# The last combine folded into the second expert stage of a graph and mixture network

## Chip, cores and metric

The program runs on one core of a Trainium2 chip. The metric is device microseconds of one execution; the kernel before takes 6694.47 us (median of 3 runs, 6690.37 to 6696.04).

## What is computed

6250 node rows of 256 numbers pass four residual layers: attention over 106250 edges, a mixture of 8 experts with the best two per node, two graph convolutions, and a second mixture with the best one per node. Only the last layer is touched:

```python
idx = jnp.argmax(probs, axis=-1)
pos = (jnp.cumsum(one_hot, axis=0) * one_hot).sum(-1).astype(jnp.int32) - 1
kept = pos < C                                  # C = ceil(1.25 * 6250 / 8)
buf = zeros((E, C, D)).at[idx, pos_safe].set(x, mode='drop')
ybuf = relu(buf @ w1 + b1) @ w2 + b2            # per expert, 256 -> 1024 -> 256
y = nan_to_num(ybuf[idx, pos_g] * (prb * kept)[:, None], nan=0.0, posinf=10000.0, neginf=-10000.0)
x = x + y                                       # the input of the mixture is layernorm(x)
```

## The kernel before

Nodes lie in 50 tiles of 128 rows (TL; 49 are in use). The stages run one after another, with a barrier of all engines between them; in a stage each engine has a stream of its own, and the engines meet at semaphores. The order of the work is the order of the code in each stream.

**prepare** (L1243) ranks and scatters the edges for some 900 us. At its start SP also fills the DRAM table `slots` with zeros (L1311).

**second_mixture_route** (L1793) finishes the convolution in `m.x`. When `m.x` is ready, SP stores it to the DRAM table `kept_x` (L1822), and after it loads all first weights and half of the second weights of the experts into `m.big` (`load_ahead`, L2038). Meanwhile the other engines compute the gate, and `route` (L821) gives each row a slot (`out.scatter`), a weight (`out.weight`, 0 for a row over the capacity) and the place of its result (`out.gather`), and each tile of slots its expert. Rows over the capacity go to spare slots from `DUMP` on. Then `stage_rows` (L925) normalizes one tile at a time on VectorE into one of four buffers `xs` (L930, with the slots copied at L933), and `scatter_rows` (L946) has GpSimd write its rows to their slots in DRAM by an indirect DMA (L950), 49 times.

**experts** (L968, its second use, names `eb_`) takes 56 tiles of 128 slots, two buffers of each kind. For tile t TensorE turns the input (`turn`, L1042), multiplies by the first weights (`up`, L1052, 16 products of 128x128) and, one tile behind, by the second (`down`, L1061, 8 products 256 wide). ScalarE copies the expert's first weights (`bring`, L1095) and applies bias and relu (L1105). VectorE copies the turned input out of PSUM (`take`, L1140) and adds the second bias (`result`, L1151); before each it reads the tile's expert number from memory (L1133). SP loads the input of tile t when tile t - 2 has been turned (L1027). ScalarE issues the store of each result tile to the DRAM table `results` (L1091). One stretch of TensorE's stream is turn(t+1), up(t), down(t-1). The second half of the second weights is loaded in this stage (L1023), and TensorE waits for it before the first `down`.

**last_combine** (L1888) reloads `kept_x` (L1634, L1635); GpSimd gathers each node tile's result rows from `results` (50 indirect DMAs, L1189); VectorE weights, clamps and adds five tiles at a time (L1929 to L1939); SP stores ten tiles at a time into `out` (L1909 to L1912).

Of the kernel before, what the change touches and what calls it, by code (L numbers as in the profile page):

```python
# [32 lines left out]
E = 8  # L33
# [755 lines left out]
DUMP = MT1 * P  # L789
assert DUMP + NB * P <= SLOTS  # L790
XS = 4
ZT = 10
assert TL % ZT == 0
CT = 5
# [127 lines left out]
    nc.tensor.matmul(r.ps_tot[:], m.ones_f[:], both, start=True, stop=True).then_inc(s_prefix, 1)  # L922


def stage_rows(nc, dve, src, mean, rstd, xs, idx, out, topk, s_xs, s_sent):  # L925

    v = nc.vector

    def tile(t, s):
        v.tensor_scalar(xs[s][:], src[:, bass.ds(t * D, D)], mean[:, bass.ds(t, 1)], rstd[:, bass.ds(t, 1)],  # L930
                        ALU.subtract, ALU.mult)
# [311 lines left out]
def prepare(nc, m, a):  # L1243

    with ExitStack() as stack:
# [11 lines left out]
        zeros = cx.sb("zeros", [P, D])  # L1257
# [42 lines left out]
        @block.sync  # L1300
        def _(sp):
            sp.wait_ge(s_zero, 1)
            for t, v in ((src, a["src"]), (dst, a["dst"])):
                sp.dma_start(t[:, 0:EC], v[0:EC * P].rearrange("(p c) -> p c", p=P)).then_inc(s_edges, 16)
                sp.dma_start(t[0:ER, EC:EC + 1], v[EC * P:EDGES].rearrange("(p c) -> p c", c=1)).then_inc(s_edges, 16)
            sp.wait_ge(s_empty, 1)
            for lst, size in ((m.list_a, CUT_A), (m.list_b, CUT_B)):
                sp.dma_start(lst.rearrange("(p c) t -> p c t", p=P), empty[:, 0:size.NTW, :]).then_inc(s_filled, 16)
            sp.wait_ge(s_edges, 64)
            load_nodes(sp, m.x[:], a["x"], s_x)  # L1310
            sp.dma_start(m.slots.rearrange("(t p) d -> p t d", p=P),  # L1311
                         zeros[:].unsqueeze(1).to_broadcast([P, SLOTS // P, D])).then_inc(s_clear, 16)
# [5 lines left out]
            sp.wait_ge(s_clear, 16)  # L1318

        @block.gpsimd  # L1320
        def _(pool):
# [75 lines left out]
        def _(dve):  # L1397
# [4 lines left out]
            v.memset(zeros[:], 0.0)  # L1402
# [388 lines left out]
def second_mixture_route(nc, m, a, experts_w):  # L1791

    with ExitStack() as stack:  # L1793
# [10 lines left out]
        xs = [cx.sb(f"xs{s}", [P, D]) for s in range(XS)]  # L1804
# [10 lines left out]
        @block.sync  # L1815
        def _(sp):
            sp.dma_start(w[:], a["gate"].rearrange("(c p) e -> p c e", p=P)).then_inc(s_w, 16)
            sp.dma_start(bias[:], row_of(a["gate_b"])).then_inc(s_w, 16)
            sp.dma_start(gbias[:], row_of(a["gb2"])).then_inc(s_w, 16)
            sp.dma_start(slope[:], row_of(a["slope"])).then_inc(s_w, 16)  # L1820
            sp.wait_ge(s_x, 1)
            sp.dma_start(m.kept_x, m.x[:]).then_inc(s_keep, 16)  # L1822

            load_ahead(sp, m, experts_w, s_ahead)
            sp.wait_ge(s_keep, 16)
# [21 lines left out]
        def _(dve):  # L1847
# [37 lines left out]
            stage_rows(nc, dve, m.x, cx.mean, cx.rstd, xs, idx, m.out1, 1, s_xs, s_sent)  # L1885


def last_combine(nc, m, a):  # L1888

    with ExitStack() as stack:  # L1890
        cx = Ctx(nc, stack, "lc", Arena(m.big, 0, BIG))
        c = combine_memory(cx, 1)
        y = cx.sb("y", [P, CT, D])
        clamped = cx.sb("clamped", [P, CT, D])
        is_num = cx.sb("is_num", [P, CT, D])
        finite = cx.sb("finite", [P, CT, D], I32)
        s_first, s_rest = cx.sem("x_first"), cx.sem("x_rest")
        s_done, s_out, s_ch, s_copy = (cx.sem(n) for n in ("done", "out", "ch", "copy"))
        block = stack.enter_context(nc.Block())

        @block.sync
        def _(sp):
            load_kept(sp, m, s_first, s_rest)
            tiles = m.x[:].rearrange("p (t d) -> p t d", d=D)
            out = a["out"][0:(NB - 1) * P, :].rearrange("(t p) d -> p t d", p=P)
            groups = (NB - 1) // GT
            with sp.Fori(0, groups) as i:
                sp.wait_ge(s_done, i + 1)
                sp.dma_start(out[:, bass.ds(i * GT, GT), :], tiles[:, bass.ds(i * GT, GT), :]).then_inc(s_out, 16)  # L1909
            sp.wait_ge(s_done, TL // GT)  # L1910
            sp.dma_start(out[:, groups * GT:NB - 1, :], tiles[:, groups * GT:NB - 1, :]).then_inc(s_out, 16)
            sp.dma_start(a["out"][(NB - 1) * P:N, :], tiles[0:LAST, NB - 1, :]).then_inc(s_out, 16)  # L1912
            sp.wait_ge(s_out, (groups + 2) * 16)

        @block.gpsimd
        def _(pool):
            gather_results(pool, c, 1, m.out1, m.results)

        @block.vector
        def _(dve):  # L1920
            v = nc.vector
            ch = Chain(dve, s_ch)

            def group(i):
                for s in range(2):
                    dve.wait_ge(c.s_in[s], (i + 1) * (16 * CT))  # L1926
                    t = i * (2 * CT) + s * CT
                    weight = m.out1.weight[0][:, bass.ds(t, CT)].unsqueeze(2).to_broadcast([P, CT, D])
                    ch.link(v.tensor_tensor(y[:], c.rows[s][:, 0, :, :], weight, ALU.mult))  # L1929

                    ch.step(v.tensor_scalar(clamped[:], y[:], -10000.0, 10000.0, ALU.max, ALU.min))  # L1931
                    ch.step(v.tensor_scalar(finite[:], y[:], 0.0, 0.0, ALU.mult, ALU.is_equal))  # L1932
                    ch.link(v.tensor_tensor(is_num[:], y[:], y[:], ALU.is_equal))  # L1933
                    ch.link(v.tensor_tensor(clamped[:], clamped[:], is_num[:], ALU.mult))  # L1934
                    dve.sem_inc(c.s_used[s], 1)  # L1935
                    v.copy_predicated(clamped[:], finite[:], y[:]).then_inc(s_copy, 1)  # L1936
                    dve.wait_ge(s_copy, i * 2 + (s + 1))
                    xt = m.x[:, bass.ds(t * D, CT * D)]
                    ch.link(v.tensor_tensor(xt, xt, clamped[:].rearrange("p t d -> p (t d)"), ALU.add))  # L1939
                dve.sem_inc(s_done, 1)  # L1940

            dve.wait_ge(s_first, 16)
            ch.at(0, 2 * 6)
            group(0)
            ch.end(1)
            dve.wait_ge(s_rest, 16)
            with dve.Fori(1, TL // GT) as i:  # L1947
                ch.at(i - 1, 2 * 6)
                group(i)
            ch.end(TL // GT - 1)  # L1950


class Names:
# [12 lines left out]
def program(nc, a):  # L1966
    with ExitStack() as stack:
# [8 lines left out]
        m.slots = dram("slots", (SLOTS, D))  # L1976
        m.results = dram("results", (SLOTS, D))
        m.kept_x = dram("kept_x", (P, TL * D))
        m.etab_a = cx.sb("etab_a", [1, CUT_A.NSUP], I32)
        m.etab_b = cx.sb("etab_b", [1, CUT_B.NSUP], I32)  # L1980
        m.a1n = cx.sb("a1n", [P, TL])
# [34 lines left out]
        with ExitStack() as held:  # L2016
# [87 lines left out]
```

## Time and profile before

| what | us |
|---|---|
| median of the runs | 6694.47 |
| the profiled execution: time | 6697.78 |
| its span | 6696.1 |
| expert stage, first to last DVE instruction | 6143.23 to 6567.87 |
| last_combine, first issue to the end of the span | 6570.74 to 6696.1 |

Of the span TensorE is busy 74%, VectorE 51%, GpSimd 63%, ScalarE 23%. A timeline line reads: start, duration, engine, line, operation, out<-in, count; in brackets the idle time of the engine before it and what ended that. SPq and ACTq are DMA issues. PEld is TensorE's weight load, which runs ahead of its matmuls. A line of the windows view gives, for a stretch, the busy time of each engine, the granted TensorE clock (1.00 is 2.4 GHz, 0.50 is 1.2 GHz), the busy share of the DMA engines and GB/s.

### The profile page before, as it was taken

The page shows a single profiled execution, that of the slowest core. Times are in us where ns is not written, and L with a number is a line of the kernel's source. Part 1 is how long each engine was busy: PE and PEld are TensorE (multiplying, and loading weights), DVE is VectorE, ACT ScalarE, POOL GpSimd, SP SyncE. Part 2 cuts the span into 40 slices and gives each one's busy share as a digit, 9 for nine tenths or more (in the row PEclk, how much of TensorE's full clock was granted, in tenths as well). Part 3 has the DMA queues.
Part 4 walks back from the last instruction along what each step waited for, and adds up shares of the span by engine and source line. Part 5 has one row for each costly group of instructions (what it writes and reads, how often), then busy time and mean ns, then how long its engine had stood idle before and what let it go on. Part 6 is the DMA issues. An engine that isn't in the chain of part 4 may idle for free. (4 is left out here: it accounts for less than half of the span.)

```text
span 6696.1 us, 110169 instructions
## 1 busy us (share of the span) xinstructions
PE 4954.8 (74%) x22818; PEld 3366.2 (50%) x22819; DVE 3428.6 (51%) x10700; ACT 1568.6 (23%) x3647; POOL 4251.5 (63%) x4380
## 2 busy tenths in 40 slices
PE   5688977777777433999946887777787887733992
PEld 3453336666666333999943333333433333323992
DVE  7687666666666661111145555554555555463115
ACT  0005654444444212555510000000000000001551
POOL 5777627777777556777765777777377777702003
PEclk7768989999999756999976666666766666655996
DMA  4100014444444632111133333334333333442113
GB/s 148 37 1 1 1 43 107 106 106 106 105 106 105 87 111 97 37 37 37 37 130 105 104 105 105 105 105 100 100 105 105 105 105 105 101 127 79 36 36 124
DMA packets 309052, 569.16 MB, mean 85 GB/s; under 512 B 99544, under 2 KB 204338, under 8 KB 307520
## 3 DMA queue, kind: packets, MB, share of 16 engines
q0 software_dynamic: 189424, 409.56, 24.3%
q1 hardware_dynamic: 96048, 136.12, 6.0%
q10 hardware_dynamic: 23328, 21.24, 0.9%
q14 instruction: 230, 1.88, 0.1%
q8 instruction: 22, 0.36, 0.0%
HBM read 469.64 MB, written 96.96 MB: 85 GB/s over the span
## 5 line engine op out<-in xcount | busy, mean ns | idle before, releaser
L519 POOL DMA_INDIRECT all_big<-table,all_big x2784 | 2676.5, 961 | 1121.6 <-issue 845.7
L747 PE MATMUL conv_ps_o<-all_big 128*128 128x256 f32 x3520 | 1774.0, 615 | 468.0 <-DMA all_big<-table,all_big 219.9
L747 PEld LDWEIGHTS conv_ps_o<-all_big 128*128 128x128 f32 x3520 | 794.5, 277 | 1446.9 <-DVE all_big L758 1128.1
L767 DVE TENSOR_TENSOR all_big<-all_big,conv_ps_o 128x256 f32 x1760 | 741.4, 421 | 1090.4 <-PE conv_ps_o L747 977.1
L193 POOL DMA_INDIRECT list_b<-first_place_b x831 | 811.7, 977 | 304.9 <-issue 261.7
L193 POOL DMA_INDIRECT list_a<-all_big x449 | 453.9, 1011 | 185.6 <-issue 140.7
L589 PE MATMUL att_ps_o<-all_big 128*128 128x256 f32 x2048 | 528.7, 405 | 35.6 <-DVE all_denom L643 34.3
L758 DVE TENSOR_SCALAR all_big<-all_lane_row,all_big 128x128 f32<-128x128 f32 x1760 | 526.7, 299 | 14.3 <-issue 14.2
L1189 POOL DMA_INDIRECT all_big<-results,all_out_gather x150 | 161.3, 1075 | 523.8 <-PEq L1890 437.9
L603 PE MATMUL att_ps_a<-all_ident_h,all_big 128*128 128x128 bf16 x1024 | 232.2, 227 | 291.7 <-DMA all_big<-table,all_big 262.2
L589 PEld LDWEIGHTS att_ps_o<-all_big 128*128 128x128 f32 x2048 | 399.7, 206 | 88.5 <-DVE all_denom L643 36.6
L1052 PE MATMUL ea_ps_h<-ea_xT,ea_own 128*128 128x128 f32 x3392 | 398.9, 276 | 0.0
L605 PE MATMUL att_ps_a<-all_ident,all_big 128*128 128x128 f32 x2048 | 398.1, 318 | 0.0
L1052 PEld LDWEIGHTS ea_ps_h<-ea_xT,ea_own 128*128 128x128 f32 x3392 | 390.2, 193 | 0.1
L1363 PE MATMUL pre_moved<-all_big 128*128 128x512 f16 x1528 | 362.3, 379 | 36.6 <-ACT all_big L1387 36.6
L1061 PE MATMUL ea_ps_y<-all_big,ea_hT 128*128 x1696 | 383.4, 379 | 0.0
L605 PEld LDWEIGHTS att_ps_a<-all_ident,all_big 128*128 128x128 f32 x2048 | 332.2, 204 | 13.7
L1151 DVE TENSOR_TENSOR ea_y<-ea_ps_y,ea_b 128x256 f32<-128x256 f32 x106 | 45.0, 425 | 567.3 <-PE ea_ps_y L1061 567.3
L1061 PEld LDWEIGHTS ea_ps_y<-all_big,ea_hT 128*128 128x128 f32 x1696 | 314.2, 190 | 38.4
L1105 ACT ACTIVATE ea_hT<-ea_ps_h,ea_b 128x128 f32<-128x128 f32 x848 | 241.5, 368 | 336.9 <-PE ea_ps_h L1052 329.1
L1387 ACT ACTIVATE all_big<-all_big,pre_value 128x128 f16<-128x128 f16 x764 | 264.8, 394 | 132.4 <-PE pre_moved L1363 96.8
L461 ACT ACTIVATE all_big<-pa_ps_t 128x512 f32<-128x512 f32 x25 | 14.9, 597 | 1170.5 <-PE pa_ps_t L433 1170.5
(301 smaller groups left out, 6352.3 us busy)
## 6 DMA issues: line engine op xcount, KB each, us to landing
all_big<-table,all_big POOLq DMA_INDIRECT x2784, 2.8
slots<-all_big SPq DMA_DIRECT2D x1, 13568.0 KB
ea_x<-slots SPq DMA_DIRECT2D x106, 128.0 KB
results<-ea_y ACTq DMA_DIRECT2D x106, 128.0 KB
list_b<-first_place_b POOLq DMA_INDIRECT x831, 2.2
table<-all_big SPq DMA_DIRECT2D x50, 256.0 KB
all_big<-in_e0w SPq DMA_DIRECT2D x1, 8192.0 KB
all_big<-in_e0w SPq DMA_DIRECT2D x2, 4096.0 KB, 16.9
```

Source lines behind the costliest of these rows:

```text
L193: pool.indirect_dma_start(out=records, out_offset=bass.IndirectOffsetOnAxis(ap=place[0:lanes, c, 0:1], axis=0), in_=place[0:lanes, c, 1:3] ...
L519: pool.indirect_dma_start(out=rows[s][:, j, :], out_offset=None, in_=table, in_offset=bass.IndirectOffsetOnAxis(ap=records[:, u * G + j, 0 ...
L589: ins = nc.tensor.matmul(ps_o[p][:], prob[p][:, j * P:(j + 1) * P], rows[s][:, j, 0:D], start=j == 0, stop=j == G - 1)
L605: ins = nc.tensor.matmul(ps_a2[p][:, cols], a2, m.ident[:], start=False, stop=True)
L747: ins = nc.tensor.matmul(ps_o[p][:], onehot[p][:, j, :], rows[s][:, j, :], start=j == 0, stop=j == G - 1)
L758: v.tensor_scalar(onehot[s % 2][:, 0, :], m.lane_row[:], key[:, bass.ds(u, 1)], None, ALU.is_equal)\
L767: v.tensor_tensor(acc, acc, ps_o[s % 2][:], ALU.add).then_inc(s_acc, 1)
L1052: ins = nc.tensor.matmul(ps_h[p][:, c * P:(c + 1) * P], own[p][:, at:at + P], xT[p][:, d * P:(d + 1) * P], start=d == 0, stop=d == DC - 1)
L1061: ins = nc.tensor.matmul(ps_y[p][:], hT[p][:, c * P:(c + 1) * P], w2[:, bass.ds(e * (HC * D) + c * D, D)], start=c == 0, stop=c == HC - 1)
L1105: nc.scalar.activation(hT[p][:, c * P:(c + 1) * P], ps_h[p][:, c * P:(c + 1) * P], func, bias=b1[:, bass.ds(e * HC + c, 1)]).then_inc(s_h, 1)
L1363: ins = nc.tensor.matmul(moved[h][:, at:end], held[p][h][:], to[p][:, at:end], start=first, stop=last)
L1387: ins = nc.scalar.activation(held[p][h][:], hot[p][:], ACT.Copy, scale=value[h][:, bass.ds(n, 1)])
```

## The change

`last_combine` goes, and with it `kept_x` and `results` for this layer. The slot table for the second mixture is a new one, `wide`, with rows of 260 numbers: the normalized row, its weight, its node number, its standard deviation (variance by 1/sd) and its mean. It is filled at the start of the program with rows of zeros and the node number 6250. `stage_rows` copies the four numbers beside each row. The residual input is stored to `out` itself. The new `last_experts` is `experts` with four input buffers; VectorE rebuilds the node's row from the normalized one, weights, clamps and adds, and GpSimd scatters the tile into `out` by node number; numbers over 6249 are skipped.

```diff
@@ prepare @@
-                         zeros[:].unsqueeze(1).to_broadcast([P, SLOTS // P, D])).then_inc(s_clear, 16)
+                         blank[:, 0:D].unsqueeze(1).to_broadcast([P, SLOTS // P, D])).then_inc(s_clear, 16)
+            sp.dma_start(m.wide.rearrange("(t p) d -> p t d", p=P)[:, 0:MT1, :],
+                         blank[:].unsqueeze(1).to_broadcast([P, MT1, WIDE])).then_inc(s_clear, 16)
...
@@ stage_rows @@
+        if extra is not None:
+            v.tensor_copy(xs[s][:, D:WIDE], extra[:, bass.ds(t, 1), :].rearrange("p a f -> p (a f)"))
...
@@ second_mixture_route @@
-            sp.dma_start(m.kept_x, m.x[:]).then_inc(s_keep, 16)
+            kept = m.x[:].rearrange("p (t d) -> p t d", d=D)
+            sp.dma_start(a["out"][0:(NB - 1) * P, :].rearrange("(t p) d -> p t d", p=P), kept[:, 0:NB - 1, :]).then_inc(s_keep, 16)
+            sp.dma_start(a["out"][(NB - 1) * P:N, :], kept[0:LAST, NB - 1, :]).then_inc(s_keep, 16)
...
-            scatter_rows(pool, m.slots, xs, idx, 1, s_xs, s_sent, s_pass)
+            scatter_rows(pool, m.wide, xs, idx, 1, s_xs, s_sent, s_pass)
...
+            ch.step(v.tensor_copy(extra[:, :, 0], m.out1.weight[0][:]))
+            ch.step(v.tensor_scalar(extra[:, :, 1], m.dump[:], float(DUMP), None, ALU.subtract))
+            ch.step(v.tensor_tensor(extra[:, :, 2], cx.var[:], cx.rstd[:], ALU.mult))
+            ch.link(v.tensor_copy(extra[:, :, 3], cx.mean[:]))
...
+def last_experts(nc, m, a, w, tiles, out):
...
+        @block.sync
...
+            for q in range(4):
+                sp.dma_start(x[q][:], wide[:, q, :]).then_inc(s_in[q], 16)
...
+            with sp.Fori(1, turns) as i:
+                for q in range(4):
+                    sp.wait_ge(s_y, i * 4 + (q - 3))
+                    sp.dma_start(x[q][:], wide[:, i * 4 + q, :]).then_inc(s_in[q], 16)
...
+        @block.gpsimd
+            for t in range(tiles):
+                pool.wait_ge(s_y, t + 1)
+                pool.sem_inc(s_pass, 1)
+                pool.indirect_dma_start(
+                    out=a["out"], out_offset=bass.IndirectOffsetOnAxis(ap=to[t % 2][:, 0:1], axis=0),
+                    in_=y[t % 2][:], in_offset=None, bounds_check=N - 1, oob_is_err=False).then_inc(s_out[t % 2], 16)
...
+            def result(t, q, sent):
+                p = q % 2
+                e = expert(t)
+                wait(dve, s_down, t + 1)
+                v.tensor_tensor(raw[:], ps_y[p][:], b2[:, bass.ds(e * D, D)], ALU.add).then_inc(s_raw, 1)
+                dve.wait_ge(s_raw, t + 1)
+                ch.link(v.tensor_scalar(gated[:], raw[:], x[q][:, D:D + 1], None, ALU.mult))
+                ch.step(v.tensor_scalar(clamped[:], gated[:], -10000.0, 10000.0, ALU.max, ALU.min))
+                ch.step(v.tensor_scalar(finite[:], gated[:], 0.0, 0.0, ALU.mult, ALU.is_equal))
+                ch.link(v.tensor_tensor(is_num[:], gated[:], gated[:], ALU.is_equal))
+                ch.step(v.tensor_scalar(node[:], x[q][:, 0:D], x[q][:, D + 2:D + 3], x[q][:, D + 3:D + 4], ALU.mult, ALU.add))
+                ch.link(v.tensor_tensor(clamped[:], clamped[:], is_num[:], ALU.mult))
+                wait(dve, s_out[p], sent)
+                v.tensor_copy(to[p][:], x[q][:, D + 1:D + 2])
+                v.copy_predicated(clamped[:], finite[:], gated[:]).then_inc(s_copy, 1)
+                dve.wait_ge(s_copy, t + 1)
+                v.tensor_tensor(y[p][:], node[:], clamped[:], ALU.add).then_inc(s_y, 1)
+
+            def body(i, first, last):
+                for q in range(4):
+                    t = i * 4 + q
+                    if not (last and q == 3):
+                        take(t + 1, (q + 1) % 2)
+                    if not (first and q == 0):
+                        result(t - 1, (q - 1) % 4, (i * 2 + ((q - 1) // 2)) * 16)
...
@@ program @@
-        experts(nc, m, "eb", second, MT1, ACT.Relu, m.out1, None)
-        with ExitStack() as held:
-            m.x = Ctx(nc, held, "third").sb("x", [P, TL * D])
-            last_combine(nc, m, a)
+        last_experts(nc, m, a, second, MT1, m.out1)
```

The rest of `last_experts` (TensorE, ScalarE, `take`) is as in `experts`, except that ScalarE issues no stores and that `down(t)` waits for the bias addition of tile t - 2 (`s_raw`).

On VectorE, one tile in the expert loop before: the turned input, the tile's expert number, one addition that writes `eb_y`.

```order
L172 REGISTER_ALU x2
L1140 COPY eb_xT<-eb_ps_x 128x256
L1133 ISA
L1133 TENSOR_LOAD all_out_expert
L1133 ISA x2
L172 ISA
L1151 ISA
L1151 TENSOR_TENSOR eb_y<-eb_ps_y,eb_b 128x256
```

The same place after the change (`result` of one tile in the last, unrolled turn of the loop, and the next `take`):

```order
L2076 TENSOR_TENSOR eb_raw<-eb_ps_y,eb_b 128x256
L2078 TENSOR_SCALAR eb_gated<-eb_raw,eb_x 128x256
L2079 TENSOR_SCALAR eb_clamped<-eb_gated 128x256
L2080 TENSOR_SCALAR eb_finite<-eb_gated 128x256
L2081 TENSOR_TENSOR eb_is_num<-eb_gated 128x256
L2082 TENSOR_SCALAR eb_node<-eb_x 128x256
L2083 TENSOR_TENSOR eb_clamped<-eb_clamped,eb_is_num 128x256
L2085 CAST eb_to<-eb_x 128x1
L2086 COPY_PREDICATED eb_clamped<-eb_finite,eb_gated 128x256
L2088 TENSOR_TENSOR eb_y<-eb_node,eb_clamped 128x256
L2067 COPY eb_xT<-eb_ps_x 128x256
```

One instruction per result became ten, and the next tile's `take` stands behind them.

On SP, the loads of the expert stage before (`eb_b` is the second bias, `in_e1w` the second weights):

```order
L1021 DMA eb_x<-slots 128x256 x2
L1022 DMA eb_b<-in_e1b 128x2048
L1023 DMA all_big<-in_e1w 128x32x256
L1025 UNCONDITIONAL_BRANCH
L1025 ISA
L1028 ISA
L1028 DMA eb_x<-slots 128x256
```

And after:

```order
L1946 DMA eb_x<-wide 128x260 x4
L1947 DMA eb_b<-in_e1b 128x2048
L1948 DMA all_big<-in_e1w 128x32x256
L1950 UNCONDITIONAL_BRANCH
L1950 ISA
L1953 ISA
L1953 DMA eb_x<-wide 128x260
```

Four tiles instead of two now stand ahead of the bias and the 4 MB of weights, and the loads in the loop are 1040 bytes a row and wait for `s_y` instead of for the turn.

## Rows read from the trace of the kernel before

**Rows 1.** Windows view, the expert stage from its third tile on.
```profile
6170.00:6556.00 386.00, 386.00 (x2660) 361.28 (x2659) 45.02 (x106) 218.42 (x480) 0.00 (x0) 1.00 0.11 35
```

**Rows 2.** Timeline, one tile of the expert stage.
```profile
6179.57 0.35 PEld L1042 LDWEIGHTS eb_ps_x<-all_ident,eb_x 128*128 128x128 f32 x2
...
6180.21 0.42 DVE L1151 TENSOR_TENSOR eb_y<-eb_ps_y,eb_b 128x256 f32<-128x256 f32 x1 [5.88 <-PE eb_ps_y L1061]
...
6181.14 0.42 DVE L1140 COPY eb_xT<-eb_ps_x 128x256 f32<-128x256 f32 x1 [0.50 <-issue]
...
6186.82 0.36 PEld L1042 LDWEIGHTS eb_ps_x<-all_ident,eb_x 128*128 128x128 f32 x2
```

**Rows 3.** Timeline, the last two results and the first gather.
```profile
6564.00 0.42 DVE L1151 TENSOR_TENSOR eb_y<-eb_ps_y,eb_b 128x256 f32<-128x256 f32 x1 [6.60 <-PE eb_ps_y L1061]
...
6567.45 0.42 DVE L1151 TENSOR_TENSOR eb_y<-eb_ps_y,eb_b 128x256 f32<-128x256 f32 x1 [3.03 <-PE eb_ps_y L1061]
...
6571.47 0.98 POOL L1189 DMA_INDIRECT all_big<-results,all_out_gather  x1 [437.88 <-PEq L1890]
```

**Rows 4.** Timeline, the end of last_combine.
```profile
6679.05 0.83 DVE L1931 TENSOR_SCALAR all_big<-all_big 128x1280 f32<-128x1280 f32 x1
...
6683.69 1.57 DVE L1936 COPY_PREDICATED all_big<-all_big 128x1280 f32<-128x1280 int32 x1
6685.41 1.49 DVE L1939 TENSOR_TENSOR third_x<-third_x,all_big 128x1280 f32 x1
...
6687.43 0.43 SPq L1912 DMA_DIRECT2D out<-third_x  x1
```

**Rows 5.** Waits view of SP, last_combine: total, times, longest.
```profile
SPq L1890 <- DMA out<-third_x: 6.4, 1, 6.4
```

**Rows 6.** Timeline, stage_rows and scatter_rows.
```profile
6071.29 1.00 POOL L950 DMA_INDIRECT slots<-rb_xs,all_big  x1 [202.43 <-DVE all_big L933]
...
6074.02 0.41 DVE L930 TENSOR_SCALAR rb_xs<-second_x,all_big 128x256 f32 x1 [2.30 <-DMA slots<-rb_xs,all_big]
...
6105.65 0.41 DVE L930 TENSOR_SCALAR rb_xs<-second_x,all_big 128x256 f32 x1 [0.79 <-DMA slots<-rb_xs,all_big]
```

**Rows 7.** Timeline, one 50-wide step of route.
```profile
6065.49 0.21 DVE L901 TENSOR_TENSOR all_big<-all_big 128x50 f32<-128x50 f32 x1
```

**Rows 8.** Timeline, prepare: end of a VectorE instruction and the DMA it releases.
```profile
200.25 0.23 DVE L1466 TENSOR_SCALAR all_big<-all_big 128x2 f32<-128x2 f32 x1
...
200.65 21.32 SPq L505 DMA_DIRECT2D table<-all_big  x5
```

**Rows 9.** Timeline, start of the expert stage.
```profile
6143.98 1.05 SPq L1021 DMA_DIRECT2D eb_x<-slots  x2
...
6146.35 0.66 PE L1042 MATMUL eb_ps_x<-all_ident,eb_x 128*128 128x128 f32 x2 [0.49 <-DMA eb_x<-slots]
...
6162.52 0.69 PE L1042 MATMUL eb_ps_x<-all_ident,eb_x 128*128 128x128 f32 x2 [9.22 <-DMA eb_x<-slots]
...
6169.09 3.62 PE L1061 MATMUL eb_ps_y<-all_big,eb_hT 128*128 x16
...
6172.33 0.36 PEld L1042 LDWEIGHTS eb_ps_x<-all_ident,eb_x 128*128 128x128 f32 x2
```

**Rows 10.** DMA view: queue, count, KB each, median us from issue to landing.
```profile
all_big<-in_wl SPq DMA_DIRECT2D x1, 256.0 KB, 2.6
...
ea_shift<-in_ln_b SPq DMA_DIRECT2D x1, 8.0 KB, 1.9
```

**Rows 11.** Timeline, a gather beside VectorE's work in last_combine.
```profile
6629.46 2.00 POOL L1189 DMA_INDIRECT all_big<-results,all_out_gather  x1 [0.30 <-issue]
```

**Rows 12.** Windows view, the start of the expert stage.
```profile
6158.00:6160.00 2.00, 0.00 (x0) 0.00 (x0) 0.00 (x0) 0.00 (x0) 0.00 (x0) 0.51 1.09 349
```

**Rows 13.** Windows view, prepare after the clear, and the route stage.
```profile
80.00:100.00 20.00, 16.09 (x103) 8.24 (x101) 18.45 (x33) 0.00 (x0) 15.12 (x17) 0.91 0.02 2
...
6010.00:6020.00 10.00, 10.00 (x51) 10.00 (x50) 3.70 (x14) 2.39 (x4) 0.00 (x0) 0.50 0.00 0
```

More of the change, by code:

```diff
@@ L791 @@
 XS = 4
+WIDE = D + 4
 ZT = 10
@@ L1884, in _ @@
             route(nc, dve, ch, m, r, 1, CAPACITY, MT1, m.out1, s_z, s_ez, s_both, s_prefix)
-            stage_rows(nc, dve, m.x, cx.mean, cx.rstd, xs, idx, m.out1, 1, s_xs, s_sent)
-def last_combine(nc, m, a):
-    with ExitStack() as stack:
[L1891 to L1898, printed above, removed]
+            ch.at(0, 4)
@@ L1899, in last_combine @@
         block = stack.enter_context(nc.Block())
+        wide = m.wide.rearrange("(t p) d -> p t d", p=P)
+        turns = tiles // 4
+        assert turns * 4 == tiles
         @block.sync
         def _(sp):
[L1903 to L1909, printed above, removed]
@@ new lines, in _, with expert, turn, up @@
+        @block.tensor
+        def _(pe):
+            pe.wait_ge(s_b1, 16)
+            nc.tensor.transpose(ps_y[0][:, 0:P], rows_b1[:], m.ident[:]).then_inc(s_tb, 1)
+            def expert(t):
+                return pe.value_load(out.expert[0:1, bass.ds(t, 1)], min_val=0, max_val=E - 1)
+            def turn(i, q):
+                pe.wait_ge(s_in[q], (i + 1) * 16)
+                wait(pe, s_xT, i * 4 + q)
+                for c in range(DC):
+                    ins = nc.tensor.transpose(ps_x[:, c * P:(c + 1) * P], x[q][:, c * P:(c + 1) * P], m.ident[:])
+                ins.then_inc(s_tx, 1)
+            def up(t, p):
+                wait(pe, s_xT, t + 1)
+                wait(pe, s_own, t + 1)
+                wait(pe, s_h, (t - 1) * HC)
+                for c in range(HC):
+                    for d in range(DC):
+                        at = d * H + c * P
+                        ins = nc.tensor.matmul(ps_h[p][:, c * P:(c + 1) * P], own[p][:, at:at + P],
+                                               xT[p][:, d * P:(d + 1) * P], start=d == 0, stop=d == DC - 1)
+                    if c % (HC // 2) == HC // 2 - 1:
+                        ins.then_inc(s_up, 1)
+            def down(t, e, p):
+                wait(pe, s_h, (t + 1) * HC)
+                wait(pe, s_raw, t - 1)
+                for c in range(HC):
+                    ins = nc.tensor.matmul(ps_y[p][:], hT[p][:, c * P:(c + 1) * P],
+                                           w2[:, bass.ds(e * (HC * D) + c * D, D)], start=c == 0, stop=c == HC - 1)
+                ins.then_inc(s_down, 1)
+            def body(i, first, last):
+                for q in range(4):
+                    t, p = i * 4 + q, q % 2
+                    if q < 3:
+                        turn(i, q + 1)
+                    elif not last:
+                        turn(i + 1, 0)
+                    up(t, p)
+                    if first and q == 1:
+                        pe.wait_ge(s_w2, 16)
+                    if not (first and q == 0):
+                        down(t - 1, expert(t - 1), 1 - p)
+            pe.wait_ge(s_set, 1)
+            turn(0, 0)
+            body(0, True, False)
+            with pe.Fori(1, turns - 1) as i:
+                body(i, False, False)
+            body(turns - 1, False, True)
+            down(tiles - 1, expert(tiles - 1), 1)
@@ new lines, in _, with expert, bring, body @@
+        @block.scalar
+        def _(act):
+            def expert(t):
+                return act.value_load(out.expert[0:1, bass.ds(t, 1)], min_val=0, max_val=E - 1)
+            def bring(t, p):
+                at = expert(t) * (DC * H)
+                nc.scalar.activation(own[p][:], w1[:, bass.ds(at, DC * H)], ACT.Copy).then_inc(s_own, 1)
+            def body(i, last):
+                for p in range(2):
+                    t = i * 2 + p
+                    e = expert(t)
+                    wait(act, s_down, t - 1)
+                    for c in range(HC):
+                        if c % (HC // 2) == 0:
+                            act.wait_ge(s_up, t * 2 + (c // (HC // 2) + 1))
+                        nc.scalar.activation(hT[p][:, c * P:(c + 1) * P], ps_h[p][:, c * P:(c + 1) * P], ACT.Relu,
+                                             bias=b1[:, bass.ds(e * HC + c, 1)]).then_inc(s_h, 1)
+                    if not last:
+                        bring(t + 2, p)
+            bring(0, 0)
+            bring(1, 1)
+            act.wait_ge(s_set, 1)
+            body(0, False)
+            with act.Fori(1, tiles // 2 - 1) as i:
+                body(i, False)
+            body(tiles // 2 - 1, True)
@@ L1922, in _ @@
             ch = Chain(dve, s_ch)
[L1924 to L1940, printed above, removed]
@@ new lines, in body @@
+            def body(i, first, last):
+                for q in range(4):
+                    t = i * 4 + q
+                    if not (last and q == 3):
+                        take(t + 1, (q + 1) % 2)
+                    if not (first and q == 0):
+                        result(t - 1, (q - 1) % 4, (i * 2 + ((q - 1) // 2)) * 16)
+            take(0, 0)
+            dve.wait_ge(s_b2, 16)
+            ch.at(0, 3 * LINKS)
+            body(0, True, False)
+            ch.end(1)
+            with dve.Fori(1, turns - 1) as i:
+                ch.at(i - 1, 4 * LINKS)
+                body(i, False, False)
@@ L1953 @@
+            ch.end(turns - 2)
+            ch.at(0, 5 * LINKS)
+            body(turns - 1, False, True)
+            result(tiles - 1, 3, ((turns - 1) * 2 + 1) * 16)
+            ch.end(1)
 class Names:
```

79 lines of the change are left out of this document (59 added, 20 removed).

## The prediction

> **What bounds the kernel now.** I read the windows view of the expert stage first. From its third tile to its end TensorE is busy all of the time, 386 us of 386, at the full clock, and the DMA engines have 11% to do [rows 1]. The timeline says how long a tile takes: from one turn to the next 7.25 us (6179.57 to 6186.82); VectorE starts the tile's one addition 0.64 us behind the turn, and is free again 0.5 us later, apart from the copy of the next turned input [rows 2]. So in this stage TensorE sets the time and VectorE has over 5 us of each tile to spare. Then the reader should see the hand-over: the last result is added at 6567.45 and done at 6567.87, and only 3.6 us later GpSimd issues the first gather [rows 3]. From there to the end TensorE does nothing; VectorE goes through five tiles at a time, and the last store is issued at 6687.43 [rows 4] and waited for, for 6.4 us [rows 5]. The stretch from 6567.87 to the end of the span, 6696.1, is 128.2 us, and nothing hides it.
>
> **The change part by part.** All times are in this execution's span.
>
> *The tail.* What is removed is 128.2 us; what takes its place is the end of the last tile. I price the ten instructions at 128x256. An addition out of PSUM takes 0.42 [rows 2]; one with a scalar per row takes 0.41 [rows 6], and so does `node`. The two immediate forms take 0.83 at 1280 wide [rows 4], so between 0.17 (in proportion) and 0.41; I take 0.25 each. The predicated copy took 0.08 more than an addition of the same width [rows 4], so 0.50. The node number is a copy of one column: less than the 0.21 of a 50-wide one [rows 7], 0.15. The sum is 0.42 + 0.41 + 0.25 + 0.25 + 0.42 + 0.41 + 0.42 + 0.15 + 0.50 + 0.42 = 3.65. Waits between them cost up to 0.15 (from 6685.26 to 6685.41 [rows 4]), and short instructions overlap, so I put the chain C at 3.9, not under 3.4 and not over 5.0 (nine gaps of 0.15).
> Result 54 starts at 6564.00 [rows 3] and ends at 6567.9. Reading the next expert's number costs the 0.5 us that stand before a `take` now [rows 2]. Result 55 starts at 6568.4, later than TensorE would let it (6567.45), and ends at 6572.3. GpSimd's scatter takes 1.00 to issue, and the rows land 1.73 later, by the first scatter of `scatter_rows`, which ended at 6072.29 and released VectorE at 6074.02 [rows 6]: 6575.0. Before, the last store was waited for until 6687.86 + 6.4 = 6694.3 and the span ended 1.8 later; I add the same. End: 6576.8, so -119.3 us.
>
> *The loop, where the price could be taken back.* An input buffer is now reloaded when its tile's result is written, four tiles ahead. TensorE turns that tile at the second turn after the one during which `result` starts: 7.25 - 0.64 = 6.61 us are left for C, SP's reaction and the load [rows 2]. SP reacts 0.17 us after VectorE (200.48 to 200.65 [rows 8]). The load itself: the stage's first one was issued at 6143.98 and used at 6146.35, 2.37 us, with other loads beside it [rows 9]; 8 KB took 1.9 and 256 KB took 2.6 [rows 10]. For 130 KB I take 2.3. Sum 3.9 + 0.17 + 2.3 = 6.4, inside 6.61 by 0.2. Nothing is lost, by a small margin. Were it X over, TensorE would lose X/2 per tile, since one round of result, load, turn, up and down serves every second tile. At the ends, 3.4 + 0.17 + 1.9 = 5.5 loses nothing, and 5.0 + 0.17 + 2.6 = 7.8 loses 0.6 per tile, 30 us over 52 tiles.
> The Trainium skill speaks against the wide rows here: by "DMA: Bandwidth & Descriptors" (How a descriptor splits into AXI transactions) a row that does not start on a 256-byte boundary costs an extra, partly unused access, and rows of 1040 bytes start on one only once in sixteen. No row of this trace shows such a load of 128 rows by SP; by that rule the load would cost a fifth or so more beats, an estimate of 0.1 us more, which leaves half of the margin.
> The next tile's `take` now stands behind C. It is needed at the same turn and finishes at 0.64 + 3.9 + 0.4 = about 5 us of 7.25: hidden, until C passes 5.9. GpSimd's scatter takes 1.0 to 2.0 us (2.00 for a gather beside VectorE's work [rows 11]) of every 7.25, and its buffer is wanted two tiles later: hidden. ScalarE loses its stores; it waits for TensorE anyway: nothing.
>
> *The start of the stage.* TensorE sat idle for 9.2 us until 6162.52, because the input of tile 2 stood behind the weights in the queue [rows 9]. Now tiles 2 and 3 are loaded ahead of them, and up(1) runs while the weights come. Those land 0.27 MB at 349 GB/s [rows 12] = 0.8 us later than now, at about 6163.3. down(0) is next: 3.62 us at full clock [rows 9], about twice that at half. After the idle time the granted clock was down to 0.51 by 6158 to 6160, some 5 us after TensorE stopped at 6153.3 [rows 9, 12]; now it stops a turn and an up later, 7.25 - 3.62 = 3.6 us, at about 6157, and restarts 6 us after. So the next turn comes at between 6166.9 and 6170.5, against 6172.33 [rows 9]. I take the later end, where the clock has fallen, less a little: -2.5 us, with the ends 0 and -5.5.
>
> *The route stage.* Four 50-wide instructions ahead of the first scatter, 0.21 each [rows 7]: +0.9. The copies of four numbers in `stage_rows` lie in VectorE's wait of 0.79 per tile for GpSimd [rows 6], which sets the pace: 0. The store of the residual input in pieces of 1 KB: the DMA engines are idle from 6010 on [rows 13], and the stage goes on to 6135, so even twice its bytes hide: 0.
>
> *The program's start.* The clear of `wide`, 7.45 MB, is 21 us at 349 GB/s [rows 12]. The engines are idle right after the first clear (2% from 80 to 100 us [rows 13]), while TensorE, VectorE and GpSimd work on data in hand; 0, with +0.2 for two more fills.
>
> *Sum.* 6696.1 - 119.3 + 0 - 2.5 + 0.9 + 0.2 = 6575.4 for the span. The profiled execution took 6697.78, 1.7 over its span, and lies 3.3 above the median 6694.47. Against the median this is 6575.4 + 1.7 - 3.3 = 6573.8, say **6574**.
>
> **Rivals.**
> *The load comes late* (C + 0.17 + load over 6.61). For it: the margin is 0.2 us, and C has ten instructions where a stretch of register work on waits is not priced. Against: the durations are upper values, since short instructions overlap. At 7.0 to 7.5 TensorE would stall 0.2 to 0.45 per tile, 10 to 23 us: 6584 to 6597. Chance 0.27.
> *GpSimd becomes the bound, and the kernel is slower.* Its scatter now checks bounds, which no DMA of the trace does. It decides when one costs more than 7.25 us; to eat the gain of 120 us over 54 tiles it must cost 7.25 + 2.2 = 9.5. At 10 us the stage would end 54 x 2.75 = 149 us later: 6574 + 149 = 6723. Against: every indirect DMA here takes 1 to 2 us [rows 6, 11]. Chance 0.02.
> *VectorE becomes the bound* (C over 5.9, so that `take` holds the turn). At 6.5 it costs 0.3 to 0.6 per tile, 16 to 31 us: 6590 to 6605. Only many gaps of over 0.2 us would do it. Chance 0.04.
> That the change does not do what it says is no case: in its order the last stage's instructions are gone from all engines.
>
> **Numbers.** My forecast has 0.67: no stall, 6574, its own bounds 6567 (start -5.5, C 3.4, runs that spread over some 6 us) to 6583 (start 0, a stall under 0.15). The range takes in the first rival and a part of the third: 6565 to 6598. A change counts from 0.2%, 13 us, which is about what runs of this kernel can tell. All cases but the second are faster by far more: faster 0.97, same 0.01, slower 0.02.
>
> **What would show it.** Turns should stay 7.25 us apart, TensorE busy throughout, with no wait for the DMA into `eb_x` after the first tiles; the chain from the bias addition to `eb_y` should take 3.9 us, and the load be used 2.3 us after its issue. The last `eb_y` should be written within 5 us of the last bias addition's start, and one scatter, some 3 us, should stand between it and the end. Turn 3 should come 2 to 6 us earlier against the start of the stage. It is wrong if turns wait for `eb_x` in each tile, if GpSimd is busy for most of a tile, or if the first 6143 us differ by more than 2 us.

## The result, and the profile after

The changed kernel takes **6583.2 us** (median of 4 runs, 6577.0 to 6584.6) against 6693.0 for the kernel before (median of 4, 6690.4 to 6696.0): a ratio of 0.9833, 95% interval 0.9818 to 0.9849. Forecast were 6574, within 6565 to 6598, so the change is faster as told, and 9 us slower than the likeliest case. The profiled execution took 6584.6 us with a span of 6582.9. Of the 9 us, 4.0 are the tail, 1.8 the start of the stage and 1.7 the work ahead of it; most of the rest is that the profiled execution lies 1.4 above the median where the forecast took 3.3 off.

Cut at the same places, the two traces give this account of the span:

| piece | before | after | difference | forecast |
|---|---|---|---|---|
| to the expert stage's first instruction | 6143.23 | 6146.05 | +2.8 | +1.1 |
| from there to the turn of tile 3 | 29.10 | 28.41 | -0.7 | -2.5 |
| turn 3 to turn 55 (turn t is the turn of tile t) | 376.87 | 376.87 | 0.0 | 0 |
| turn 55 to the end of the span | 146.90 | 31.57 | -115.3 | -119.3 |
| span | 6696.1 | 6582.9 | -113.2 | -120.7 |

**The loop.** The windows view from the third tile to the end of the loop (start and end, length, then busy us of PE, PEld, DVE, ACT, POOL, the clock, DMA share and GB/s) answers to [rows 1]:

```profile
6174.00:6550.00 376.00, 376.00 (x2597) 352.06 (x2597) 189.50 (x572) 214.73 (x468) 51.20 (x52) 1.00 0.11 34
```

TensorE is still busy for all of it. VectorE went up from 45 us of 386 to 190 of 376, and GpSimd from nothing to 51, with no effect on it. The timeline of one tile, beside [rows 2]:

```profile
6174.46 0.36 PEld L1978 LDWEIGHTS eb_ps_x<-all_ident,eb_x 128*128 128x128 f32 x2
...
6174.99 0.42 DVE L2076 TENSOR_TENSOR eb_raw<-eb_ps_y,eb_b 128x256 f32<-128x256 f32 x1 [17.59 <-PE eb_ps_y L1997]
...
6178.03 0.42 DVE L2088 TENSOR_TENSOR eb_y<-eb_node,eb_clamped 128x256 f32<-128x256 f32 x1
6178.37 0.42 DVE L2067 COPY eb_xT<-eb_ps_x 128x256 f32<-128x256 f32 x1
6178.62 7.59 SPq L1953 DMA_DIRECT2D eb_x<-wide  x2
6179.36 1.02 POOL L1960 DMA_INDIRECT out<-eb_y,eb_to  x1 [43.18 <-POOLq L1959]
...
6181.71 0.36 PEld L1978 LDWEIGHTS eb_ps_x<-all_ident,eb_x 128*128 128x128 f32 x2
```

One tile is 7.25 us as before. The chain from the bias addition to the written result takes 3.46 us here (6174.99 to 6178.45) and 3.45 to 3.58 over the loop, SP issues the reload 0.17 later, and GpSimd begins its scatter 0.91 later. The DMA view gives the reload's landing:

```profile
eb_x<-wide SPq DMA_DIRECT2D x56, 130.0 KB, 2.1
```

**The start of the stage**, beside [rows 9]. The weights for the first `down` now come last:

```profile
6146.05 0.17 DVE L2056 MEMSET eb_rows_b<- 128x128 f32 x1 [13.23 <-PEq L166]
...
6149.32 0.43 SPq L1948 DMA_DIRECT2D all_big<-in_e1w  x1
...
6168.66 6.18 PE L1997 MATMUL eb_ps_y<-all_big,eb_hT 128*128 x16 [8.15 <-DMA all_big<-in_e1w]
...
6174.68 0.38 PE L1978 MATMUL eb_ps_x<-all_ident,eb_x 128*128 128x128 f32 x2
```

**The end.** The timeline has the last result and the last scatter; behind them the view of line 1907, the end of the stage's block, has what the engines' sequencers (POOLq, SPq and so on in the rows) do there: engine, operation, count, shortest, median and longest ns, first and last start. DRAIN is an instruction that every engine has there:

```profile
6573.25 0.43 DVE L2088 TENSOR_TENSOR eb_y<-eb_node,eb_clamped 128x256 f32<-128x256 f32 x1
6574.55 0.98 POOL L1960 DMA_INDIRECT out<-eb_y,eb_to  x1 [3.10 <-DVE eb_y L2088]
```

```profile
L1907 POOLq EVENT_SEMAPHORE  x2: 17/17/17, 6581.6 to 6581.7; - x2
...
L1907 DVEq DRAIN  x1: 464/464/464, 6573.3 to 6573.3; - x1
L1907 POOLq COMPARE_BRANCH  x1: 38/38/38, 6576.8 to 6576.8; - x1
L1907 POOLq DRAIN  x1: 4628/4628/4628, 6576.9 to 6576.9; - x1
```

GpSimd's wait for its scatters is over at 6576.8. Then it drains, 4.63 us, and only then does the barrier let the program end. The forecast had no such term, though the trace of before has it: its route stage ended so (the same view, line 1793).

```profile
L1793 POOLq DRAIN  x1: 4067/4067/4067, 6138.1 to 6138.1; - x1
...
L1793 POOLq EVENT_SEMAPHORE  x2: 17/17/17, 6142.2 to 6142.3; - x2
```

In the last stage of before (line 1890) the drain began with five gathers still to come, took longer, and cost nothing, since SP was waiting for the last store until 6694.3 [rows 4, 5]:

```profile
L1890 POOLq DRAIN  x1: 11602/11602/11602, 6666.7 to 6666.7; - x1
```

### The profile page after: what moved, and what is told of

It is laid out like the page before. It is cut to its first block and busy times, and to the rows that moved or that the text cites. A ratio compares the mean times of both kernels' runs of the same rounds, so it can differ in the third digit from the quotient of the medians.

```text
span 6582.9 us, 110313 instructions
## 1 busy us (share of the span) xinstructions
PE 4977.7 (76%) x22818; PEld 3381.3 (51%) x22819; DVE 3515.2 (53%) x11189; ACT 1571.0 (24%) x3647; POOL 4237.0 (64%) x4386
## 5 line engine op out<-in xcount | busy, mean ns | idle before, releaser
L1960 POOL DMA_INDIRECT out<-eb_y,eb_to x56 | 55.1, 984 | 384.2 <-DVE eb_y L2088 334.5
```

## Experiments

All are made from the changed kernel. Times without an interval are single profiled runs, read by stretches of the trace rather than by their total, because the work ahead of the expert stage varies by itself: its first instruction came at 6140.9 to 6147.3 in the nine profiled runs whose code is the same up to there.

### The 9.2 us behind the last result: whose are they?

From the end of the last result (6573.68) to the end of the span (6582.9) it is 9.2 us. Three runs change who comes last.

**e1_sp_waits**: SP behind its loop, then GpSimd behind its own.

```diff
+            for p in range(2):
+                sp.wait_ge(s_out[p], 16 * (tiles // 2))
...
-            for p in range(2):
-                pool.wait_ge(s_out[p], 16 * (tiles // 2))
```

> The wait for the last two scatters stands on SP in place of GpSimd; nothing else differs. In the changed kernel 9.2 us lie between the last result (6573.68) and the end of the span (6582.9), where the prediction had 4.5. Theory A, GpSimd itself is slow to see its own wait end and to hand over: SP sees the end sooner, and the span ends some 4 us earlier against the last result, at about 5 us. Theory B, whatever GpSimd does after an indirect DMA (it ends the program late even with nothing to wait for): still 9 us. The loop is the same in both: 7.25 us per tile.

Last result at 6570.84, end of span 6578.7: 7.9 us. SP sees the scatters done at 6573.8, and then everyone waits for GpSimd, whose drain began before its scatter was out:

```profile
L1907 POOLq DRAIN  x1: 5849/5849/5849, 6571.5 to 6571.5; - x1
L1907 SPq COMPARE_BRANCH  x1: 38/38/38, 6573.9 to 6573.9; - x1
...
L1907 SPq EVENT_SEMAPHORE  x1: 17/17/17, 6577.5 to 6577.5; - x1
```

Theory A falls: the drain ends 4.7 us behind the scatter (6572.69 to 6577.4) without any wait of GpSimd's. Moving the wait saves the 1.3 us that it took.

**e2_quiet_end**

```diff
-            for t in range(tiles):
+            for t in range(tiles - 2):
...
-                pool.wait_ge(s_out[p], 16 * (tiles // 2))
+                pool.wait_ge(s_out[p], 16 * (tiles // 2 - 1))
```

> GpSimd leaves out the scatters of the last two tiles, which hold no token of this input, and waits for the earlier ones alone; so its last indirect DMA is over some 14 us before the last result. Theory A (GpSimd slow only while it waits for its own DMA) and theory B (it needs 5 to 6 us after its last indirect DMA, whenever that was): the span ends about 2 us after the last result instead of 9.2, since both costs now lie beside TensorE's last tiles. Theory C, the end costs this much whatever engine comes last: about 9.2 less the 0.9 + 1.0 + some 1.7 us of the scatter, so 5.5 us.

Last result at 6568.2, end of span 6569.6: 1.4 us, where theory C had 5.5. The drain was over before the last result:

```profile
6567.77 0.42 DVE L2088 TENSOR_TENSOR eb_y<-eb_node,eb_clamped 128x256 f32<-128x256 f32 x1
```

```profile
L1907 POOLq DRAIN  x1: 4465/4465/4465, 6560.6 to 6560.6; - x1
L1907 DVEq DRAIN  x1: 464/464/464, 6567.8 to 6567.8; - x1
```

**e3_plain_end**: GpSimd as in e2_quiet_end, and SP behind its loop.

```diff
-            for t in range(tiles):
+            for t in range(tiles - 2):
...
+            for p in range(2):
+                sp.wait_ge(s_y, tiles - 1 + p)
+                sp.dma_start(m.spare[p * P:(p + 1) * P, :], y[p][:]).then_inc(s_plain, 16)
+            sp.wait_ge(s_plain, 32)
```

> The results of the last two tiles, which hold no token of this input, are stored by SP into a spare tensor with a plain store, and SP waits for those; GpSimd scatters the other 54. The last thing is now a plain store of 128 KB. If the late end belongs to GpSimd's indirect DMA (theories A and B): 0.2 for SP, some 2 us to land, 1.8 to the end, about 4 us from the last result to the end of the span instead of 9.2. Theory C, any store at the end costs this much: 8 to 9 us.

Last result at 6572.46, end of span 6575.7: 3.2 us, 6 less than with the scatter; theory C falls here too, and the drain was over by 6569.4:

```profile
6572.03 0.43 DVE L2092 TENSOR_TENSOR eb_y<-eb_node,eb_clamped 128x256 f32<-128x256 f32 x1
```

```profile
L1907 POOLq DRAIN  x1: 4465/4465/4465, 6564.9 to 6564.9; - x1
```

What is left to tell is whether the drain is work that only moves if it is left out.

**e9_no_drain**: the same edit in the route stage and in the last stage.

```diff
-        block = stack.enter_context(nc.Block())
+        block = stack.enter_context(nc.Block(no_gpsimd_drain=True))
```

> The stage that routes and the last stage end without GpSimd's drain instruction; GpSimd still waits for all of its scatters by their semaphores. In the changed kernel that drain takes 4.07 us at the end of the route stage (from 6140.9) and 4.63 us at the end of the program (from 6576.9), in both with every other engine done. The earlier runs with less at the end gave 0.083 us of drain per indirect DMA of the stage (49 of them 4.07, 54 of them 4.47, 56 of them 4.63). Theory A, the drain alone is what the prediction had left out: the span ends 4.6 us after the last result instead of 9.2, and the expert stage's first instruction comes 4.1 us earlier behind the last scatter's end (7.4 instead of 11.5 from its issue at 6134.6). Theory B, the time is the clearing up of the DMA rings and is only moved: what follows (the last wait, or the next stage's scatters) takes it on, and the span is the same.

The end of the span, 6573.8, is now 4.5 us behind the last result, and the stage's first instruction 7.4 us behind the issue of the last scatter of the route stage, as theory A has it:

```profile
6135.86 1.57 POOL L953 DMA_INDIRECT wide<-rb_xs,all_big  x1 [0.30 <-issue]
...
6143.22 0.17 DVE L2056 MEMSET eb_rows_b<- 128x128 f32 x1 [9.31 <-PEq L166]
...
6568.89 0.43 DVE L2088 TENSOR_TENSOR eb_y<-eb_node,eb_clamped 128x256 f32<-128x256 f32 x1
6570.19 0.98 POOL L1960 DMA_INDIRECT out<-eb_y,eb_to  x1 [3.10 <-DVE eb_y L2088]
```

A scatter in the expert stage still takes 0.98, and the loop 7.25 per tile, so theory B's price did not turn up in what follows the two stage ends.

### The loop: how much room was there?

**e4_longer4**

```diff
                 ch.link(v.tensor_tensor(clamped[:], clamped[:], is_num[:], ALU.mult))
+                for _ in range(4):
+                    ch.link(v.tensor_tensor(raw2[:], gated[:], gated[:], ALU.add))
```

> Four more additions, each waited for, in every result (their output is not used): the chain from the bias addition to the written result grows from 3.46 by about 1.8 to 5.3 us, and so the reload of the input starts that much later. By the trace of the changed kernel the room for it is 7.25 - 0.5 = 6.7 us, and the reload takes 0.17 + 2.1: margin 1.0. Theory A (the prediction's rule): the excess X = 0.8 us is lost once in two tiles, 0.4 per tile, 7.65 us per tile, some 21 us over 52 tiles, and TensorE waits for the input's DMA. Rival 1: lost in every tile, 8.05 per tile, 42 us. Rival 2: VectorE's next copy of the turned input, which stands behind the chain, comes too late instead, and TensorE waits for that; at 0.5 + 5.3 + 0.5 = 6.3 of 7.25 it should not. Rival 3: the margin is larger, 7.25 per tile.

The chain is 5.38 us long here (6400.40 to 6405.78), and tile for tile 1.83 longer than in the changed kernel. Over 51 tiles the loop takes 392.1 us in place of 369.6: 0.44 more per tile, where 8.05 us per tile (rival 1) would be 0.8 more. In these rows the wait comes in every second turn, as theory A says; the turn between comes without one:

```profile
6400.82 0.43 PE L1979 MATMUL eb_ps_x<-all_ident,eb_x 128*128 128x128 f32 x2 [0.58 <-DMA eb_x<-wide]
...
6408.18 0.42 PE L1979 MATMUL eb_ps_x<-all_ident,eb_x 128*128 128x128 f32 x2
...
6416.27 0.43 PE L1979 MATMUL eb_ps_x<-all_ident,eb_x 128*128 128x128 f32 x2 [0.65 <-DMA eb_x<-wide]
```

If the loss is half of the excess, the excess is 0.88, and the room in the changed kernel 1.83 - 0.88 = 0.95 us; the rows of the changed kernel give 0.92 without this rule (7.25 - 0.53 - 0.17 - 2.1 - 3.53, the mean chain of the loop). Not all of the loss is in waits that the trace names: the waits of TensorE for this DMA in the loop are 29, together 11.4 us of the 22.5, and in some stretches all turns are some 7.6 to 7.8 us apart. No wait of TensorE in the loop is put down to VectorE's copy of the turned input.

**e7_pitch**

```diff
+PITCH = 320
-        m.wide = dram("wide", ((MT1 + NB) * P, WIDE))
+        m.wide = dram("wide", ((MT1 + NB) * P, PITCH))
...
-        wide = m.wide.rearrange("(t p) d -> p t d", p=P)
+        wide = m.wide.rearrange("(t p) d -> p t d", p=P)[:, :, 0:WIDE]
```

(with the additions of e4_longer4; the blank rows and the staged rows are 320 wide too)

> As e4_longer4 (four more additions in each result, output not used), with the rows of the wide tensor 1280 bytes apart in place of 1040, so that each begins on a 256-byte boundary; the load still takes 1040 bytes of each. In e4_longer4 the reload is on the path: 7.69 us per tile, with 0.65 of TensorE's waits in every second tile. Theory A (rows off the boundary cost some 0.1 us of the load): the load lands at 2.0 instead of 2.1 and a tile takes 7.64, 2.6 us less over the loop. Theory B, the boundary does not matter to a load of this size: 2.1 and 7.69.

The load lands in 2.1 us and a tile takes 7.705, against 2.1 and 7.688. Theory B: nothing is gained. The rule that the prediction cited from the Trainium skill ("DMA: Bandwidth & Descriptors", How a descriptor splits into AXI transactions) does not show at this size. Worked out for the sixteen starts that a row of 1040 bytes can have, that rule gives an estimate of a tenth more beats in the mean (36.5 in place of 33), and five accesses from any start: the prediction's fifth is the worst start, and its extra access does not arise here.

**e8_scatter4**

```diff
-                pool.indirect_dma_start(
-                    out=a["out"], out_offset=bass.IndirectOffsetOnAxis(ap=to[t % 2][:, 0:1], axis=0),
...
+                for dest in [a["out"]] + m.spare:
+                    pool.indirect_dma_start(
+                        out=dest, out_offset=bass.IndirectOffsetOnAxis(ap=to[t % 2][:, 0:1], axis=0),
...
```

> Every result is scattered four times, three of them into spare tensors. One scatter takes 0.98 us of GpSimd; four with their gaps some 4.5 of the 7.25 us of a tile. Theory A (GpSimd hidden): turns stay 7.25 us apart, and only the end is later, by three more scatters, some 3.3 us. Rival 1, scatters in a row or their writes cost more than 1.8 us each: GpSimd sets the pace, at 8 us per tile or more, 40 us and up. Rival 2, GpSimd's work slows VectorE's chain: the written result comes later than 3.46 us after the bias addition, and the tile grows only past 4.5.

In the loop theory A holds: 7.25 us per tile, with a scatter every 1.29 us. The sign of rival 2 is there too, the chain grew to 3.86 us at most, but it stays inside the room. The timeline, two of a tile's four:

```profile
6554.96 0.98 POOL L1961 DMA_INDIRECT out<-eb_y,eb_to  x1 [1.81 <-DVE eb_y L2089]
6556.25 0.99 POOL L1961 DMA_INDIRECT spare<-eb_y,eb_to  x1 [0.30 <-issue]
```

The end is 9.6 us later, not 3.3: from the last result (6572.2) to the end of the span (6591.0) it is 18.8 us. Three scatters are 3.9 of it, 1.1 is the tile before, whose scatters were still being issued, and 4.6 is the drain, which grew:

```profile
L1907 POOLq DRAIN  x1: 9202/9202/9202, 6580.5 to 6580.5; - x1
```

### The start of the stage

**e5_weights_first**

```diff
-            sp.dma_start(b2[:], row_of(w.b2.rearrange("e d -> (e d)"))).then_inc(s_b2, 16)
             sp.dma_start(m.big[:, AHEAD:BIG].rearrange("p (e c d) -> p e c d", c=HC, d=D),
                          w.w2[E // 2:E].rearrange("e (c p) d -> p e c d", p=P)).then_inc(s_w2, 16)
+            sp.dma_start(b2[:], row_of(w.b2.rearrange("e d -> (e d)"))).then_inc(s_b2, 16)
...
+                    if first and q == 1:
+                        dve.wait_ge(s_b2, 16)
                     if not (first and q == 0):
...
-            dve.wait_ge(s_b2, 16)
```

> SP issues the second half of the weights ahead of the bias rows, and VectorE waits for the bias only ahead of the first result. In the changed kernel the first down product waits 8.15 us for those weights, and starts 22.6 us after the stage's first instruction; turn 3 comes at 28.4. Theory A, the weights come by bandwidth, behind the 1 MB of broadcast bias rows: they land 1 MB / 349 GB/s = 3 us earlier, down(0) at 19.6 and turn 3 at 25.4 or earlier. Theory B, something else in the weights' own transfer sets when they land: no change, 22.6 and 28.4.

Its timeline:

```profile
6140.92 0.17 DVE L2056 MEMSET eb_rows_b<- 128x128 f32 x1 [13.54 <-PEq L166]
...
6160.25 5.40 PE L1997 MATMUL eb_ps_y<-all_big,eb_hT 128*128 x16 [4.76 <-DMA all_big<-in_e1w]
6165.27 0.35 PEld L1978 LDWEIGHTS eb_ps_x<-all_ident,eb_x 128*128 128x128 f32 x2
```

down(0) at 19.3 and turn 3 at 24.35 behind the stage's first instruction: theory A. The nine profiled runs with the old order have down(0) at 21.2 to 22.6, so the 3.3 us against the first of them are 1.8 to 3.3. The run e11 below has the same edit and has down(0) at 19.4.

**e6_x_late**: the second loop stands behind the bias and the weights.

```diff
-            for q in range(4):
+            for q in range(2):
                 sp.dma_start(x[q][:], wide[:, q, :]).then_inc(s_in[q], 16)
...
+            for q in range(2, 4):
+                sp.dma_start(x[q][:], wide[:, q, :]).then_inc(s_in[q], 16)
```

> Undoes one part: the inputs of tiles 2 and 3 are again issued behind the weights and bias, as before the change; the rest is the changed kernel. Stage start to turn 3 was 29.1 us before the change and is 28.4 now. Theory A, the order of these loads is worth only these 0.7 us, because the first down product waits for the weights either way: 29.1 again. Theory B (the prediction's step): the order is worth 2.5 us, and something else in the stage's start has eaten 1.8 of it: 30.9.

Its timeline, TensorE from turn 2 to turn 3:

```profile
6167.55 0.69 PE L1980 MATMUL eb_ps_x<-all_ident,eb_x 128*128 128x128 f32 x2 [9.29 <-DMA eb_x<-wide]
6172.85 3.62 PE L1999 MATMUL eb_ps_y<-all_big,eb_hT 128*128 x16
6176.31 0.38 PE L1980 MATMUL eb_ps_x<-all_ident,eb_x 128*128 128x128 f32 x2
```

By the product's record of turn 3, 29.0 us behind the first instruction (6147.34), where the kernel before has 29.3 and the changed kernel 28.6. That is theory A; theory B's 30.9 is out. But the seven runs with the changed kernel's start and an unaltered program up to it spread from 27.2 to 28.6 (mean 27.9), so the order of the loads is worth 0.3 to 1.8 us, and the 0.7 of the account above is one draw from that.

### A faster version

**e10_control** is the changed kernel again.

> The changed kernel once more, unaltered, on the same chip as the next run: 6583 us, within the 4 us to either side that its runs so far spread over.

Median 6583.7 us (5 runs, 6580.8 to 6587.7). Against the kernel before, 0.9827, interval 0.9814 to 0.9841.

**e11_best** puts together the edit of e5_weights_first and, for all stages, that of e9_no_drain.

> The changed kernel with no GpSimd drain at the end of any stage, and the second half of the weights issued ahead of the bias rows. By the traces a GpSimd drain is the last thing at the end of four stages: 8.07 us (from 2599.3), 5.20 (3403.8), 4.07 (6140.9) and 4.63 (6576.9), together 22.0; the weights gave 4.1 in their own run. Theory A, both add up: 26 us less than the control, 6557. Theory B, drains are only moved to a later place: 4 us less, 6579.

Median 6559.7 us (5 runs, 6556.1 to 6562.3), 0.9789 of the kernel before, interval 0.9775 to 0.9802: 24 us faster than the control on the same chip, where theory A has 26 and theory B 4. It beats both kernels. GpSimd still waits for the semaphores of its scatters ahead of each stage's end.

## Why the prediction was right, and where it missed

**The tail, -119.3 forecast, -115.3 measured.** The mechanism was right: the whole last stage went, and what replaces it is one result and one scatter. Term by term from result 55 on, shifted by the 2.13 us by which turn 55 came later: the result was written at 6573.68 where 6574.4 was forecast (the chain, 3.8 us there and 3.46 in the loop, was priced at 3.9, and reading the expert's number at 0.5 took less); the scatter began 0.87 us later instead of at once; it took 0.98 against 1.00; its landing was seen 1.27 later against 1.73. Together these come out 0.4 us early. The step that failed is the last one: "Before, the last store was waited for until 6687.86 + 6.4 = 6694.3 and the span ended 1.8 later; I add the same". From the end of GpSimd's wait to the end of the span it is 6.1 us, 4.3 too many for that term, and the 4.63 us drain is what stands there. e2, e3 and e9 show it: the span ends 1.4, 3.2 and 4.5 us behind the last result where the drain is hidden or left out, 9.2 where it is last. The prediction's own sign ("one scatter, some 3 us, should stand between it and the end") did not come either. The 1.8 was taken from a program in which SP came last, and the change makes GpSimd the last engine.

**The loop, 0 forecast, 0.00 measured.** Right, and its margin was mis-sized on the safe side. 0.2 us were forecast; the rows give 0.92, from a chain of 3.53 in the mean (not 3.9), a reload of 2.1 (not 2.3), and a bias addition that begins 0.53 us behind the turn (not 0.64). The rule for the other side, X/2 per tile, fits e4: a chain longer by 1.83 is 0.91 over, 0.46 per tile, and 0.44 was measured. So the rival of the late load, given 0.27, needed another 0.9 us of chain. The 0.1 us for the odd row length was not found (e7).

**GpSimd as the bound (0.02) and VectorE as the bound (0.04)** did not come. The scatter with its bounds takes 0.98 us, as one without does, and e8 shows that four of them fit in a tile. VectorE's copy for the next turn ended at 6178.79, 2.9 us ahead of that turn. The prediction's limit for it, a chain of 5.9, is 6.2 by its own rows (7.25 - 0.64 - 0.42); neither was reached.

**The start of the stage, -2.5 forecast, -0.7 measured** in the profiled pair, and -0.7 to -2.2 over the seven like runs by the product's record. The sign was right and the ends 0 and -5.5 held, but the 2 to 6 us earlier that should have shown it came in only two of the seven. The step that was too hopeful is "Those land 0.27 MB at 349 GB/s [rows 12] = 0.8 us later than now, at about 6163.3". Its "now" fits the windows view of the kernel before, where almost no traffic was left by 6163, so the weights had come by then and waited for up(1), which ran at half clock:

```profile
6162.00:6163.00 1.00, 0.48 (x2) 0.48 (x3) 0.00 (x0) 0.00 (x0) 0.00 (x0) 0.50 0.07 23
6163.00:6164.00 1.00, 1.00 (x6) 1.00 (x6) 0.42 (x1) 0.00 (x0) 0.00 (x0) 0.50 0.00 0
```

In the changed kernel the weights were used 22.6 us after the stage's first instruction, which corresponds to 6165.8 in the time of before: 2.5 us later than forecast, and 1.1 to 2.5 over the nine runs with the old order. The loads up to there are the same 5.8 MB in both kernels, but in the changed one the traffic thins out over its last 3 us before it ends. Why, no run shows. The price of the clock was about right: it fell to 0.50 after TensorE stopped at 6160.5, and down(0) took 6.18 us where twice 3.62 was the most. The windows view of the changed kernel there:

```profile
6160.00:6162.00 2.00, 0.51 (x5) 0.32 (x3) 0.00 (x0) 1.36 (x6) 0.00 (x0) 1.00 1.09 349
6162.00:6164.00 2.00, 0.00 (x0) 0.00 (x0) 0.00 (x0) 1.58 (x1) 0.00 (x0) 0.86 1.09 347
6164.00:6166.00 2.00, 0.00 (x0) 0.00 (x0) 0.00 (x0) 0.00 (x0) 0.00 (x0) 0.50 0.68 218
6166.00:6168.00 2.00, 0.00 (x0) 0.00 (x0) 0.00 (x0) 0.00 (x0) 0.00 (x0) 0.50 0.11 36
```

**Route and program start, +1.1 forecast, +2.8 measured.** Nine runs with this code reach the stage at 6144.0 in the mean, +0.8 against the one profile of before, with a spread of 6.4 us; the difference from the forecast is no finding. The prediction had named a difference of over 2 us here as a sign of being wrong; with that spread the bound was too narrow to tell anything. No price of the wider clear or of the store in small pieces shows: prepare ends at 935.1 (934.5 before), and SP was through with the route stage's transfers at 6017.6, 127 us ahead of the stage's end.

## What to carry to other kernels

Price the end of a stage by the engine that will be last after the change, and look in the trace at what that engine's sequencer does there; an overhead that was hidden behind another engine's wait comes into the open when the other work goes. For a buffer that is reloaded several steps ahead, the sum of chain, reaction and landing against the time to its next use told rightly that nothing would be lost, and what an overrun costs: it is divided by the number of tiles that one round trip serves, two here. In this kernel the stages whose indirect DMAs are waited for by semaphore did without GpSimd's drain (e9, e11).

## What was not expected of the hardware

- GpSimd's drain at the end of a stage grew with the scatters of rows that it had issued in it: 49 took 4.07 us, 54 took 4.47 and 56 took 4.63, 0.08 us for each one more. Their number alone does not set it: e8's 224 took 9.20. In the changed kernel the first mixture's route, which issues 96 scatters of two numbers a row (`list_b`) and then 98 of rows, took 8.07, and the first expert stage, with 623 of the former, only 5.20. What sets the time, the runs do not show. The rows of these two stages (the views of lines 1539 and 974):

```profile
L1539 POOLq DRAIN  x1: 8073/8073/8073, 2599.3 to 2599.3; - x1
...
L974 POOLq DRAIN  x1: 5200/5200/5200, 3403.8 to 3403.8; - x1
```

- GpSimd began a scatter 0.9 us after VectorE's result, where SP issued a load 0.17 us after the same one.
- The scatters of the last two tiles, which hold no node of this input and so write nothing, take the same 0.98 us.
